# A convolution and state-space block on eight cores: layer 1 in plain fp32, regrouped by column kind

## What was changed

- Layer 1's convolution, gate and state sum use plain fp32 operands; the splits on VectorE and GpSimd are gone. Convolution: 3 matmuls for each tile instead of 9. Gate: all 8 tiles first, each as two matmuls of 32 rows x 64 columns.
- The step size is computed from Bs (32 rows for each direction) instead of from xc with folded weights; it and the state sum are done for all four directions of a kind at once. All element products are on VectorE, none on GpSimd.
- For the last pair, the direct term and the scan term are not added by VectorE: TensorE accumulates both, in the centring and in the output product. The output and variance products use 64 rows instead of 128.
- ScalarE does layer 1 with four table switches from the first Softplus to Log/Exp instead of six.
- Layer 0: the first pack holds 32-column tiles of two weights, which VectorE spreads on the diagonal; the channel gate scales v instead of the weights, spatial attention runs in two column halves, the last concatenation product as one full-width matmul for each half, and y is centred by one matmul instead of two summed ones. `keep_warm` counts change from (6, 1, 4, 14, 1, 4, 4) to (4, 1, 4, 9, 5, 6, 4, 3).
- The final MLP runs in two column halves, and the output leaves in two DMAs.

Its core (removed lines mostly left out, as they stand in the listing above):

```diff
...
-PACK_A = [("p1", P), ("center32", P), ("p1_b", 1)]
-PACK_X = [("x", PIX), ("mean32", P)] + [(v, 1) for v in A_VECS]
+PACK_A = [("p1", C), ("center", C), ("p1_b", 1)] + [(v, 1) for v in A_VECS]
+PACK_X = [("x", PIX)]
...
             pe.wait_ge(idle_ready, 1)
             keep_warm(WARM[0], 7)
             pe.wait_ge(loaded["pack_a"], 16)
-            mm(ps[:, PREP_BANK, 0:P], part("p1"), part("center32"), start=True, stop=True)
-            mm(ps[:, PREP_BANK, P:P + 1], part("center32"), part("p1_b"), start=True, stop=True).then_inc(prep_ready, 1)
+            for r in range(R):
+                last = mm(ps[Q4[r], PREP_BANK, 0:C], part("p1")[Q4[r]], part("center")[Q4[r]], start=True, stop=True)
+            last.then_inc(prep_ready, 1)
+            pe.wait_ge(center_ready, 1)
+            for c in range(2):
+                mm(bank(CEN_BANKS[c]), center32[:], part("p1_b").broadcast_to([P, HALF]), start=True, stop=False)
...
-            keep_warm(WARM[4], LATER_FREE_BANK)
+            keep_warm(WARM[7], TINY_BANK)
             pe.wait_ge(mix_ready, 1)
-            mm(bank(SI1_BANK), w_mix[:, 0:P], vs[:], start=True, stop=True).then_inc(si_ready, 1)
+            for c in range(2):
+                mm(quarter(bank(SI1_BANKS[c]), c), w_mix[:, 0:P], quarter(vs, c), start=True, stop=True).then_inc(si_ready, 1)
+            for c in range(2):
+                pe.wait_ge(sg_ready, c + 1)
+                mm(quarter(bank(SI2_BANKS[c]), c), part("si2"), quarter(sg, c), start=True, stop=True).then_inc(sp_ready, 1)
...
+            def convolve_tokens(q, i, sl):
                 kind, dirs = pair(q)
...
+                for k in range(TAPS):
+                    last = mm(bank(2 * sl + i, COLS[kind]), w_conv[:, kind, k], window(x2_tok if kind else x1_tok, kind, dirs[i], k),
+                              start=(k == 0), stop=(k == TAPS - 1))
+                if i:
+                    last.then_inc(conv_ready, 1)
...
+            def gates(dirs, slots):
                 for i, d in enumerate(dirs):
...
+            def states(kind):
+                for b, name, signal in ((STATE_BANKS[0], "w_B", b_in), (STATE_BANKS[1], "w_C", c_in)):
+                    for d in range(DIRS):
+                        last = mm(bank(b, COLS[kind], Q4[d]), part(name), xc[:, 2 * kind + d // 2, d % 2, 0:COLS[kind]], start=True, stop=True)
                     last.then_inc(signal, 1)
...
+            def by_direction(kind, slots, weights, data, signal):
+                for d in range(DIRS):
+                    last = mm(bank(2 * slots[d // 2] + d % 2, COLS[kind]), weights[Q4[d]], data[Q4[d], kind, 0:COLS[kind]], start=True, stop=True)
+                last.then_inc(signal, 1)
...
+                by_direction(kind, slots, part("w_dt"), bs, dt_in)
+            def s_products(kind, slots):
+                pe.wait_ge(bc_ready, kind + 1)
...
+            tokens_ready(0)
+            tokens_ready(1)
+            gates((0, 1), (0, 2))
+            tokens_ready(2)
+            tokens_ready(3)
             pe.wait_ge(x1_ready, 1)
...
+            gates((2, 3), (3, 1))
+            pe.wait_ge(wc_ready, 1)
+            for q, sl in ((0, 0), (1, 2)):
+                pe.wait_ge(zs_ready, q + 1)
+                for i in range(2):
+                    convolve_tokens(q, i, sl)
+            pe.wait_ge(x2_loaded[0], 2 * 16)
+            pe.wait_ge(zs_ready, PAIRS)
+            convolve_tokens(2, 0, 1)
             pe.wait_ge(xc_ready, 2)
...
+            states(0)
+            step(0, (2, 3))
+            convolve_tokens(2, 1, 1)
             pe.wait_ge(dt_ready, 1)
...
+            s_products(0, (0, 2))
+            pe.wait_ge(dt_ready, 2)
+            pe.wait_ge(x2_loaded[1], 2 * 16)
+            for i in range(2):
+                convolve_tokens(3, i, 3)
             pe.wait_ge(xc_ready, 3)
...
             pe.wait_ge(yg_ready, 1)
             for i in range(2):
...
+                centre(0, i, 1)
+            pe.wait_ge(xc_ready, 4)
+            states(1)
+            step(1, (2, 3))
+            pe.wait_ge(sqL_ready, 1)
+            s_products(1, (0, 1))
             pe.wait_ge(yg_ready, 2)
...
+            pe.wait_ge(dt_ready, 3)
             for i in range(2):
...
+                centre(1, i, 2)
+            pe.wait_ge(g_ready, 4)
+            pe.wait_ge(v_ready, 3)
+            for i in range(2):
+                centre_direct(3, i, 0)
+            pe.wait_ge(dt_ready, PAIRS)
             pe.wait_ge(yg_ready, 3)
...
             for i in range(2):
                 centre(2, i, 3)
...
+            for i in range(2):
+                pe.wait_ge(u_ready, PAIRS + i)
+                centre_scan(3, i, 0)
+            def by_pixel(dirs, banks, weights, data, signal):
...
+                            col = token_phase(kind, ph)
+                            r = R - 1 - col if FLIP_W[d] else col
+                            first = 1 if col == R - 1 else 0
+                            half_rows = slice(DI * ph, DI * (ph + 1))
+                            summands = data[kind]
+                            for n, t in enumerate(summands):
...
+                                last = mm(bank(b, HALF, Q4[r]), weights[half_rows, ph], src, start=(n == 0), stop=(n == len(summands) - 1))
...
+            def variance_of(dirs):
+                by_pixel(dirs, VARL_BANKS[dirs[0] // 2], m64, ((sqs,), (sqs,)), varL_in)
+            def output_of(dirs):
+                by_pixel(dirs, OUT_BANKS[dirs[0] // 2], w_out, ((yb,), (yb, dt) if dirs[0] else (yb,)), out_in)
+            pe.wait_ge(sqL_ready, 3)
+            pe.wait_ge(v_ready, PAIRS)
+            variance_of((0, 1))
             pe.wait_ge(sqL_ready, 5)
...
+            variance_of((2, 3))
+            output_of((0, 1))
+            output_of((2, 3))
+            pe.wait_ge(lnL_ready, 1)
+            keep_warm(WARM[5], 2)
+            pe.wait_ge(od_ready, 1)
+            mm(bank(CEN2_BANK), center32[:], x1[:], start=True, stop=False)
+            for d in range(DIRS):
+                pe.wait_ge(od_ready, d // 2 + 1)
+                last = mm(bank(CEN2_BANK), center32[:], od[:, d], start=False, stop=(d == DIRS - 1))
+            last.then_inc(cen2_in, 1)
...
+            for c in range(2):
+                pe.wait_ge(tn2_ready, c + 1)
+                for r in range(R):
+                    last = mm(quarter(bank(HID_BANKS[c][r]), c), w1g[Q4[r]], quarter(tn2, c)[Q4[r]], start=True, stop=True)
                 last.then_inc(h_in, 1)
...
+            for c in range(2):
+                pe.wait_ge(h_ready, c + 1)
+                for r in range(R):
+                    last = mm(quarter(bank(W2_BANKS[c]), c)[Q4[r]], part("w2"), quarter(hidden[:, r], c), start=True, stop=True)
+                last.then_inc(w2_in, 1)
...
+            gated(0, 0)
+            gated(2, 2)
+            gated(1, 3)
+            gated(3, 1)
             convolved(0, 0)
...
+            convolved(1, 2)
             table(SOFTPLUS)
             step_size(0, 2)
             step_size(1, 3)
             table(SILU)
             convolved(2, 1)
...
+            convolved(3, 3)
             table(SOFTPLUS)
...
+            square(0, 1)
+            step_size(2, 2)
+            step_size(3, 3)
+            square(1, 2)
             table(LOG_EXP)
...
+                v.tensor_copy(tokens_in(x1_tok, d), tokens_out(d)).then_inc(odd_ready, 1)
+                if d == 1:
+                    dve.wait_ge(x1_in, 1)
+                    v.scalar_tensor_tensor(out=x1[:], in0=bank(X1_BANK), scalar=b_x1[:], in1=half(y, 0), op0=ALU.add,
+                                           op1=ALU.add).then_inc(x1_ready, 1)
...
+                dve.wait_ge(b_in, kind + 1)
+                v.tensor_copy(b, bank(b_bank, COLS[kind])).then_inc(bs_ready, 1)
+                dve.wait_ge(bs_ready, kind + 1)
+                dve.wait_ge(c_in, kind + 1)
+                v.tensor_tensor(product, bank(c_bank, COLS[kind]), b, ALU.mult).then_inc(bc_ready, 1)
+            ZS_AT = (1, 3, 2, 4)
+            def direct(q):
...
+                dve.wait_ge(zs_ready, ZS_AT[q])
+                v.scalar_tensor_tensor(out=tiles(yb, q), in0=tiles(xc, q), scalar=part("D"), in1=tiles(zs, q),
+                                       op0=ALU.mult, op1=ALU.mult).then_inc(g_ready, 1)
+            def scanned(q, sl):
+                dve.wait_ge(s_in, 1)
+                dve.wait_ge(v_ready, q + 1)
+                v.tensor_tensor(tiles(dt, q), slot(sl, q), tiles(dt, q), ALU.mult).then_inc(u_ready, 1)
+                dve.wait_ge(u_ready, q + 1)
+                v.tensor_tensor(tiles(yb, q), tiles(yb, q), tiles(dt, q), ALU.add).then_inc(yg_ready, 1)
+            def gated_state(q, sl):
+                dve.wait_ge(s_in, 2)
+                dve.wait_ge(g_ready, q + 1)
+                v.tensor_tensor(tiles(zs, q), slot(sl, q), tiles(zs, q), ALU.mult).then_inc(v_ready, 1)
+            direct(0)
+            direct(1)
+            state_products(0)
+            for q in range(2):
```

(127 more changed lines are left out.)

497 lines of the change are left out of this document (168 added, 329 removed).

## The program it belongs to

```python
def _L0_conv_ref(inp, ...):
    x = gelu(ln2d(conv1x1(inp, p1_w, p1_b), n1_g, n1_b))
    x_cnn, attn_in = jnp.split(x, 2, axis=1)
    x_cnn = gelu(dwconv3x3(x_cnn, dw_w, dw_b))
    pooled = x_cnn.mean(axis=(2, 3), keepdims=True)
    ch_ia = jax.nn.sigmoid(conv1x1(gelu(conv1x1(pooled, ci_w1, ci_b1)), ci_w2, ci_b2))
    attn = attention_cc(attn_in, ch_ia, qkv_w, qkv_b, qdw_w, qdw_b, temp)   # v = ch_ia * v
    x_cnn = conv1x1(x_cnn, pc_w, pc_b)
    sp_ia = jax.nn.sigmoid(conv1x1(gelu(conv1x1(attn, si_w1, si_b1)), si_w2, si_b2))
    x = gelu(conv1x1(jnp.concatenate([sp_ia * x_cnn, attn], axis=1), cat_w, cat_b))
    y = x + inp
    x1, x2 = jnp.split(conv1x1(ln2d(y, n2_g, n2_b), f1_w, f1_b), 2, axis=1)
    return conv1x1(x1 * x2, f2_w, f2_b) + y

def _L1_conv_ref(x, ...):      # 4 directions: x and its three flips
    xn = _ln(xs, ln1_g, ln1_b)
    # _ss2d, for each direction:
    xi, z = jnp.split(xf @ in_w, 2, axis=-1)
    xc = silu(dwconv3x3(xi) + conv_b)
    Bs, Cs = jnp.split(xc @ xproj_w, 2, axis=-1)
    dt = softplus(Bs @ dt_w + dt_b)
    y = dt * jnp.sum(Bs * Cs, axis=-1, keepdims=True) + xc * D
    out = _ln(y * silu(z), nrm_g, nrm_b) @ out_w
    # the four directions flipped back and averaged, plus x
    h = _ln(x, ln2_g, ln2_b)
    return x + gelu(h @ w1 + b1) @ w2 + b2
```

## Baseline

| | us |
|---|---|
| time, median of 2 runs (lowest, highest) | 94.33 (94.02, 94.64) |
| the profiled execution | 94.59 |
| its span on the slowest core (core 6); all cores | 92.8; 89.4 to 92.8 |
| TensorE matmul busy in the span | 84.1 (91%), of which `keep_warm` 10.6 |
| ScalarE busy | 53.6 (58%) |
| VectorE busy | 44.9 (48%) |
| GpSimd busy | 19.6 (21%) |

### One profiled run, no edit

The page is one execution under the profiler, slowest core; times in us unless marked ns, Lnnn a source line. Parts: engine busy times, 40 slices in busy tenths (PEclk is TensorE's granted clock), DMA queues, the critical chain, the costliest instruction groups (busy, mean ns, idle before and its releaser), DMA issues.

```text
span 92.8 us, 1436 instructions; the slowest of 8 cores (89.4 to 92.8 us)
## 1 busy us (share of the span) xinstructions
PE 84.1 (91%) x552; PEld 56.7 (61%) x552; DVE 44.9 (48%) x110; ACT 53.6 (58%) x96; POOL 19.6 (21%) x24
## 2 busy tenths in 40 slices
PE   5969999999999969987899998999999999998670
PEld 5945897454743535645799955984985654336420
DVE  1010329459780553418970037851939998433210
ACT  5004892285822197469833497538864988474940
POOL 7305604800000560000000074005706600000000
PEclk9999999999965999999999999999999999999999
DMA  2979993000000000000009960000000000000001
GB/s 50 231 208 313 300 333 133 7 0 0 0 0 4 0 0 0 7 0 0 0 12 210 241 137 0 7 0 0 0 0 0 0 0 7 0 0 0 0 0 64
DMA packets 1686, 5.25 MB, mean 57 GB/s; under 512 B 192, under 2 KB 448, under 8 KB 1680
## 3 DMA queue, kind: packets, MB, share of 16 engines
q1 hardware_dynamic: 1680, 5.17, 20.8%
HBM read 3.64 MB, written 0.15 MB: 41 GB/s over the span
## 4 chain that ended last, share of the span: by engine, by line
PE 67%; DVE 13%; ACT 9%; DMA 5%; issue 2%; SPq 0%; DVEq 0%
PE ps L341 7%; DMA pack_x_sb<-pack_x 5%; PE ps L308 5%; PE ps L473 4%; PE ps L478 4%; PE ps L586 4%; PE ps L474 4%; PE ps L507 3%; PE ps L395 3%; PE ps L497 3%; PE ps L312 2%; PE ps L324 2%; DVE bc_lo L965 2%; PE ps L516 2%; DVE bc_hi L963 2%
## 5 line engine op out<-in xcount | busy, mean ns | idle before, releaser
L1058 POOL TENSOR_TENSOR yb<-xc,zs 128x576 f32<-128x576 f32 (+1 forms) x4 | 5.9, 1477 | 27.1 <-ACT zs L734 27.1
L308 PE MATMUL ps<-idle 128*128 128x128 f32 x68 | 10.6, 310 | 1.0 <-DVE idle L804 1.0
L308 PEld LDWEIGHTS ps<-idle 128*128 128x128 f32 x68 | 9.9, 220 | 1.4 <-DVE idle L804 1.0
L473 PE MATMUL ps<-x_parts,wc_hi 128*128 128x288 f32 (+1 forms) x24 | 7.3, 319 | 0.0
L474 PE MATMUL ps<-x_parts,wc_lo 128*128 128x288 f32 (+1 forms) x24 | 7.0, 306 | 0.0
L730 ACT ACTIVATE xc<-ps,pack_c_sb 128x576 f32<-128x576 f32 (+1 forms) x4 | 3.0, 762 | 6.7 <-PE ps L478 6.7
L341 PE MATMUL ps<-xa,pack_q_sb 128*32 128x288 f32 x48 | 6.6, 410 | 0.0
L341 PE MATMUL ps<-xb,pack_q_sb 128*32 128x288 f32 x48 | 6.6, 410 | 0.0
L958 DVE COPY bs<-ps 64x312 f32<-64x312 f32 (+1 forms) x3 | 1.4, 472 | 8.5 <-PE ps L497 8.4
L312 PE MATMUL ps<-sq,pack_x_sb 128*128 128x288 f32 x12 | 4.4, 483 | 0.8 <-DVE sq L903 0.6
L507 PE MATMUL ps<-yb,pack_d_sb 128*128 128x288 f32 (+1 forms) x16 | 5.0, 434 | 0.1
(11 more groups left out here) (217 smaller groups left out, 195.0 us busy)
## 6 DMA issues: line engine op xcount, KB each, us to landing
x_parts<-x_parts SPq DMA_DIRECT2D x3, 338.0 KB, 4.8
pack_d_sb<-pack_d SPq DMA_DIRECT2D x1, 992.0 KB, 12.1
pack_r_sb<-pack_r SPq DMA_DIRECT2D x1, 966.5 KB, 9.7
pack_q_sb<-pack_q SPq DMA_DIRECT2D x1, 408.0 KB, 6.8
pack_c_sb<-pack_c SPq DMA_DIRECT2D x1, 373.5 KB, 12.5
pack_x_sb<-pack_x SPq DMA_DIRECT2D x1, 354.0 KB, 4.8
x_parts<-x_parts SPq DMA_DIRECT2D x1, 337.5 KB, 6.0
pack_b_sb<-pack_b SPq DMA_DIRECT2D x1, 330.0 KB, 5.6
```

Source lines behind the costliest of these rows:

```text
L308: mm(ps[:, b, 0:P], idle[:], idle[:], start=True, stop=True)
L473: mm(here, wc_hi[:, kind, k], window(hi, kind, d, k), start=(k == 0), stop=False)
L1058: g.tensor_tensor(tiles(yb, q), tiles(xc, q), tiles(zs, q), ALU.mult).then_inc(xz_ready, 1)
```

## On the chip

Faster: a run takes 8.8% less time than it did.

The kernel after takes 85.94 us (median of 11 runs, 85.57 to 87.26) beside 94.59 us for the kernel before on the same chip; the ratio is 0.912, 95% interval 0.908 to 0.916. The profiled execution took 85.83 us. Its spans are 83.3 to 84.0 us on the eight cores, where those of before were 89.4 to 92.8. Some executions of each kernel come out slower as a whole; the ratios, and the ranges of spans over several executions, are of the faster ones alone.

What follows compares the result with a forecast made beforehand. TensorE was taken to bound layer 1 except for VectorE's splits of the state product. 94.3 - 6 - 2.7 - 0.5 = 85.1, plus 1.2 for waits: 86.3 us, 8 times in 10 between 83.3 and 90.5.

Steps and rivals of the forecast that it cites:

- 6 us less in layer 1: Layer 1: 1 + 4 + 1 + 4.5 us gained, less 3 and 1.5 us lost, so 6 us less.
- 2.7 in layer 0: Layer 0: separate centring of x goes (1.17 us), spatial attention in halves about 1, shorter warming before the convolutions 0.5.
- 0.5 in the last MLP: Final MLP: running it in halves gives 0.5 us.
- 1.2 put back as a reserve for new waits: Whole kernel: 1.2 us added back to 85.1 for waits in the new single order.
- the splits counted as 4.5 us of their own: Layer 1: VectorE's splits leave the chain, about 4.5 us of VectorE time saved.
- narrow step and sum matmuls: Layer 1: step size (4.2 us) and state sum (2.2 us) become overlapping row tiles, perhaps 2.5 us together, 4 us less.
- gate 1: Layer 1: the gate falls from 3.4 us to 2 to 3 us, counted as 1 us less.
- output and variance 1: Layer 1: sixteen output or variance matmuls took 2.14 us; on half the rows they should save 1 us.
- 2 for the convolution: Layer 1: plain fp32 takes a convolution tile from 1.3 to 1.5 us; eight tiles lose about 2 us.
- 1 for the centring: Layer 1, last pair: centring both terms adds two matmuls, costing 1 us.
- the products taken over from GpSimd: Layer 1: VectorE takes over GpSimd's products, giving back perhaps 1.5 us.
- the centring of x that goes and the spatial attention in halves: Layer 0: dropping the separate centring of x saves 1.17 us, spatial attention in halves about 1 us more.

## Looking back

### Why the prediction came true in size, and which of its steps did not

The forecast was 86.3 us: 6 us less in layer 1, 2.7 in layer 0, 0.5 in the last MLP, and 1.2 put back as a reserve for new waits. Measured: 85.94 us, ratio 0.912 (0.908 to 0.916).

**The main cause of the outcome.** TensorE has less to do in layer 1, because matmuls on different groups of 32 rows overlap. Between the end of the token turning and the end of the final centring TensorE is busy for 36.5 of 37.2 us in the kernel before and for 32.8 of 33.4 in the kernel after (core 0). With the step size and the state sum over all 128 rows again, and nothing else changed, it is busy for 38.1 of 38.7 us there, and the kernel after took 91.06 and 92.45 us in two executions instead of 85.94: four matmuls took 2.21 us instead of 0.77. That one part of the change is worth at least 5.1 us of the 8.7 gained; without it layer 1 would have become 1.4 us longer. The Trainium skill says in "TensorEngine Tiling (Array Packing)", Key Properties, that different tiles can load weights and multiply in parallel. The trace agrees: 0.77 us for four narrow ones, where one full one takes 0.5. Of the 8.8 us by which the slowest core's span fell (92.8 to 84.0), layer 1 gives 3.8 and the tail 0.8. Layer 0 and its start give 4.2, where a core that nothing disturbed (core 0) gained 1.6; most of the other 2.6 us is TensorE's clock, as told below.

**The chain of layer 1, summed.** On core 0 for before and after, core 4 for the kernel before with only the state sum's splits removed, from the end of the turning to the end of the final centring, in us of the chain of waits:

| | before | before, no splits in the state sum | after |
|---|---|---|---|
| convolution | 10.6 | 10.6 | 12.7 |
| gate | 3.6 | 3.6 | 2.3 |
| states B and C | 2.3 | 3.5 | 1.4 |
| step size and state sum | 4.1 | 9.3 | 2.3 |
| centring of y for the norm | 2.7 | 4.6 | 5.7 |
| variance and output | 3.4 | 3.4 | 2.9 |
| final centring | 0.8 | 0.8 | 2.4 |
| idle matmuls | 0 | 0 | 1.5 |
| TensorE in all | 27.6 | 35.8 | 31.3 |
| VectorE and ScalarE | 8.7 | 2.3 | 1.8 |
| issue | 0.8 | 0.2 | 0.4 |
| total | 37.1 | 38.3 | 33.4 |

The chain gives a stretch to VectorE where VectorE's piece ended last, even if TensorE worked beneath it. So TensorE's line can grow from 27.6 to 31.3 us although its busy time fell from 36.5 to 32.8.

**The step that failed: the splits counted as 4.5 us of their own.** The prediction subtracted 4.5 us for VectorE's splits (the high and low parts that it makes of each operand) and, beside them, 4 us for narrow step and sum matmuls. These are not two gains. In the kernel before, three quarters of the step matmuls ran beneath the very waits for VectorE that end in the splits: the chain shows 1.05 us of 4.4, and TensorE stood idle for 0.32 and 0.17 us in those two waits. With the splits of the state sum removed alone, its matmuls in plain fp32 over 64 rows, TensorE's part of the chain rose from 27.6 to 35.8 us and the kernel became slower, 95.60 against 94.40 us (ratio 1.012, 1.003 to 1.020), layer 1 by 1.2 us. Of the 8.2 us that TensorE's part rose, 1.7 are the longer sum; the rest had been hidden. With the same sums on 32 rows the kernel became faster, 0.988 (0.978 to 0.997). So the removal of the splits pays only together with a TensorE that has less to do. I first held the opposite, that the vanished waits were the gain, since the two chains read so (off-TensorE pieces 9.5 to 2.2 us); the run with the splits removed refuted it.

The sum shows the same. The prediction's terms for TensorE alone (gate 1, step and sum 4, output and variance 1, less 2 for the convolution and 1 for the centring) come to 3 us, and TensorE's busy time fell by 3.7. Its other terms, 4.5 for the splits less 1.5 for the products taken over from GpSimd, make another 3 us, and there was no such idle time to win: 0.7 us of the 37.2.

The prediction also read the chain of layer 1 as TensorE's except for the splits. It held 8.7 us of VectorE and ScalarE, of which the splits were 4.1.

**Steps that held in layer 1.** That plain fp32 makes the convolution 2 us slower: 10.6 to 12.7 on the chain. That the gate falls to 2 to 3 us: 2.3. That centring both terms of the last pair costs 1 us of TensorE: from 4.6, where no wait hides any of it, to 5.7. That the narrow step and sum save 4 us of TensorE's work: 4.4 and 3.1 us in the kernel before, four calls of 0.70 to 0.85 after.

**Terms that were mis-sized or missing.** Output and variance on half the rows saved 0.5 us, not 1. Left out was the end of layer 1. From the last output product to the end of the final centring it takes 3.3 us before, mostly ScalarE and VectorE scaling the last direction, and 4.0 after: six idle matmuls of 1.53 us, then five centring matmuls that wait for pairs of directions (the centring alone 0.8 to 2.4 us). On core 1 the scaled outputs of the first pair of directions are written at 72.57 us and those of the last at 73.91; without the idle matmuls three of the five could have run from 72.6 on, so the idle ones cost 1.3 us at most, an estimate from these times. A version without the idle matmuls was not run.

**Layer 0 gave less than forecast on an undisturbed core, and more on the one that counts.** The forecast had 2.7 us. Core 0 gained 1.6 until the end of the turning; from the slowest core before (6) to the slowest after (1) it is 4.2. The term that was too large is the centring of x that goes and the spatial attention in halves, 2.2 us together: from the start of spatial attention to the centring of y core 0 took 4.88 us before and takes 4.44 after. TensorE's part of the chain there fell from 4.3 to 2.9 us, and waits for ScalarE and VectorE took most of the place. The 2.6 us between the 4.2 and the 1.6 are mostly TensorE's clock, of which the prediction did not speak although the spread of the cores' spans before (89.4 to 92.8 us) was there to see: 1.5 us are a fall of the granted clock on core 6, and of the 1.1 us at the start, up to the first convolution, 0.5 are that core 6 of before began its product of x 0.55 us after core 0 (6.06 against 5.51; in the kernel after 0.09 us lie between cores 1 and 0) and 0.6 are the pace of what follows.
- In the kernel before, three of eight cores ran the first product of x, two matmuls, in 2.26 us, where core 0 takes 1.21 and passes its first half on after 0.74, and started the first convolution at 15.3 to 15.4 us instead of 13.5 to 14.0. That is about the pace of the lower clock level, 1.2 GHz instead of 2.4, though the granted clock in the profile's rows reads 1.00 there. With six idle matmuls instead of one ahead of it no core was slow in it, and the kernel before took 93.04 instead of 95.16 us (0.977, 0.971 to 0.983). The kernel after adds the bias of the first projection by two matmuls that run while x is under way. With these taken out all eight cores had 2.26 us, and it took 87.54 us (0.926, 0.920 to 0.932, beside 0.912). So this fill, in the diff a way to add a bias, is worth 1.3 us of the result (0.0138 of 94.6). The traces point to whether the pace has risen before x comes, rather than to the wait by itself: core 5 of before waited longest of all, 1.12 us, and had the fast product; its idle matmul had taken 0.47 us, where those of the three slow cores took 0.77. The reverse does not hold: core 2 had 0.77 and a fast product. The Trainium skill, "TensorE: Matmul & The Clock Gate", Part 1, says that the array starts at half rate, that activity lifts it, and that the moment varies with how the hardware's observation falls on the kernel. The runs agree in that other cores come late each time: cores 1, 4 and 6 in one profile, cores 2 and 7 or 1, 2 and 4 in those of its variants with the same start.
- On cores 5 and 6 of before the granted clock fell to about half (1.2 GHz) for 3 us, beginning between 24 and 27 us, and cost about 1.5 us (6.39 us on core 6 against 4.88 on core 0 for the stretch from spatial attention to the centring of y). TensorE had been busy almost without a break since the first convolution (4.87 of 5 us from 20 to 25 on core 6), but so it had on cores whose clock stayed at 1.00 (core 0: 2.00 of 2.00 us in each stretch from 22 to 28). In the profile after no core shows it there; the clock falls at about 81 us, with TensorE almost idle. Why it fell, and why it moved, is open: no run isolated it. The kernel before with six idle matmuls still had it on core 4 (6.36 us for the same stretch).

That the total was near is luck, because these errors went opposite ways: layer 1 gave 2.2 us less than forecast, layer 0 on the slowest core 1.5 us more, by the clock, and the tail 0.3 more; and 1.2 us had been put back as a reserve.

### What to carry to other kernels

A wait in the chain of waits is not a gain until one knows what the waiting engine's own queue does beneath it: compare an engine's busy time in the stretch with the length of the stretch, and if it is nearly all busy (here 36.5 of 37.2 us), cut its work (narrow row tiles that overlap) before cutting the wait. When the metric is the slowest of eight cores, put two cores' chains side by side before summing terms: here 3.3 us lay between cores running the same program, and filling TensorE's first wait for data gained 2 us in the kernel before without any change of the work.

### What of the hardware was not expected

- At the start of a program the granted clock reads 1.00 although the same two matmuls take 2.26 us on one core and 1.21 on another. The durations tell the pace there, not the clock column.
- With six idle matmuls ahead of it the first real product of x starts 0.9 us later (6.06 to 6.99 on core 6), and the next stage still starts 0.5 us earlier.
- What a drop of the granted clock costs depends on what TensorE has to do when it comes: 1.5 us at 26 us in the kernel before; at 81 us in the kernel after, TensorE is busy for only 0.45 of the last 3 us.
